# Two graph attention layers: ORs spread between the mask splits, a new order in chunk 0, operands of tiles 8 to 15 prepared in the last chunk, the last run closed in two halves

### Which function is being tuned?

```python
def setup_inputs(seed=0):
    ...
        x = -0.000929 + 1 * jax.random.normal(jax.random.fold_in(_gk, 1), (4096, 128), jnp.float32)
        _a = jax.random.bernoulli(jax.random.fold_in(_gk, 2), 0.000976562, (4096, 4096))
        _a = jnp.logical_or(_a, jnp.swapaxes(_a, -1, -2))
        _a = jnp.logical_or(_a, jnp.eye(4096, dtype=bool))
    ...

def reference(x, adj, L0_gnn_W, L0_gnn_a, L1_gnn_a):
    def _L0_gnn_ref(h, adj, W, a):            # H = 4 heads, D = 32
        Wh = (h @ W).reshape(N, H, D)
        s_src = jnp.einsum('nhd,hd->nh', Wh, a_src)
        s_dst = jnp.einsum('nhd,hd->nh', Wh, a_dst)
        e = s_src[:, None, :] + s_dst[None, :, :]
        e = jnp.where(e >= 0, e, ALPHA * e)
        e = jnp.where(adj[:, :, None] > 0, e, NEG_INF)
        attention = jax.nn.softmax(e, axis=1)
        h_prime = jnp.einsum('ijh,jhd->ihd', attention, Wh)
        return jax.nn.elu(h_prime.reshape(N, H * D))
    def _L1_gnn_ref(x, adj, a):
        x_tan = _logmap0(x)                   # arctanh(norm) * x / norm
        wh1 = x_tan @ a[:D]
        wh2 = x_tan @ a[D:]
        e = jax.nn.leaky_relu(wh1 + wh2.T, ALPHA)
        scores = jnp.where(adj > 0, e, NEG_INF)
        attention = jax.nn.softmax(scores, axis=1)
        x_tan_prime = attention @ x_tan
        return _proj(_expmap0(x_tan_prime))   # tanh(norm) * v / norm, norm held below 1
    x = _layernorm(x + _L0_gnn_ref(x, adj, L0_gnn_W, L0_gnn_a), axis=-1)
    x = _layernorm(x + _L1_gnn_ref(x, adj, L1_gnn_a), axis=-1)
    return x
```

### What was edited?

It has four parts. The ORs of layer two, before in a clump of six or seven behind the splits of each run, go one by one before and behind the closing and behind each split; their three buffers lie elsewhere, since operand groups 1 and 2 now take the columns of two heads each. In chunk 0 VectorE's comparison for the next unit comes behind the AND of this one, the casts of a head are done together, and the third quarter is turned ahead of unit 5 in place of unit 4, with quarter 2 taken by ScalarE one unit later. Operand group 1 (tiles 8 to 15) is prepared within units 25 to 30 of the last chunk, in which the steps ahead of it come three units or more earlier, and the order between the layers is new. The last run is evacuated, closed and stored two tiles at a time.

```diff
--- before.py
+++ after.py
@@ -191,11 +191,28 @@
         quarter = adj_tiles[:, :, :].rearrange("p (k b) n -> p k (b n)", k=2)
         late = adj_tiles[:, :, :].rearrange("p a n -> p (a n)")
-        moving_flat = moving[:, :, :, :].rearrange("p t h w -> p (t h w)")
-        def moving1(g):
-            flat = late[:, 0:2 * GT * W1].bitcast(BF16) if g == 0 else moving_flat[:, (g - 1) * GT * W1:g * GT * W1]
-            return flat.rearrange("p (t w) -> p t w", w=W1)
+        late_operands = late[:, 0:2 * GT * W1].bitcast(BF16).rearrange("p (t w) -> p t w", w=W1)
+        last_operands = moving[:, PARTS * GT:T, :, :].rearrange("p t h w -> p t (h w)")
+        def operand1(g, k, side):
+            if g == 0:
+                return late_operands[:, k, side * PARTS * K1:(side + 1) * PARTS * K1]
+            if g == NG - 1:
+                return last_operands[:, k, side * PARTS * K1:(side + 1) * PARTS * K1]
+            return moving[:, PARTS * k:PARTS * (k + 1), 2 * (g - 1) + side, 0:K1]
+        def three(ap):
+            return ap if len(ap.shape) == 3 else ap.rearrange("p (q k) -> p q k", q=PARTS)
+        def moving_part(g, side, q):
+            if g == 0:
+                return late_operands[:, :, (side * PARTS + q) * K1:(side * PARTS + q + 1) * K1]
+            if g == NG - 1:
+                return last_operands[:, :, (side * PARTS + q) * K1:(side * PARTS + q + 1) * K1]
+            return moving[:, 0:PARTS * GT, 2 * (g - 1) + side, 0:K1].rearrange("p (t q) k -> p t q k", q=PARTS)[:, :, q, :]
...
@@ -230,8 +247,7 @@
             mean_var=of_ring(RT, 2).rearrange("p (t k) -> p t k", k=2))
         seen = of_ring(CHECK).bitcast(I32)
         low_bits = of_ring(CHECK // 16).bitcast(I32)
-        free = (NG - 1) * GT * W1
-        check_in = [moving_flat[:, free + n * 2 * CHECK:free + (n + 1) * 2 * CHECK].bitcast(I32) for n in range(3)]
+        check_in = [of_ring(CHECK).bitcast(I32), first_part[:, 0:CHECK].bitcast(I32), second_part[:, 0:CHECK].bitcast(I32)]
         CB = len(check_in)
         s_rows1 = s_rows[:, 0, :].rearrange("p (y i) -> p y i", y=2)
...
                 self.inv_std = inv_std
                 self.asked, self.given, self.ready = sems(f"{name}_asked", f"{name}_given", f"{name}_ready")
                 self.stored = sems(f"{name}_stored0", f"{name}_stored1")
-            def dve(self, step, v, e):
-                dve, y = step.engine, e % 2
-                raw2, raw, scratch, norm, gain, big, root = (self.small[:, k, :] for k in range(7))
-                work, result = self.work, self.result[:, y, :, :]
+                self.turns, self.answers, self.stores = 0, 0, [0, 0]
+            def dve(self, step, v, e, lo=0, hi=RT):
+                dve, y, tiles = step.engine, e % 2, hi - lo
...
-            def act(self, act, e):
+            def act(self, act, lo=0, hi=RT):
...
-            def store(self, sp, e):
-                sp.wait_ge(self.ready, e + 1)
-                sp.dma_start(out_rows[:, e * (RT // 2):(e + 1) * (RT // 2), :], paired(self.result[:, e % 2, :, :]))\
+            def store(self, sp, e, lo=0, hi=RT):
+                self.stores[e % 2] += 1
+                sp.wait_ge(self.ready, sum(self.stores))
+                sp.dma_start(out_rows[:, (e * RT + lo) // 2:(e * RT + hi) // 2, :], paired(self.result[:, e % 2, lo:hi, :]))\
                     .then_inc(self.stored[e % 2], 16)
...
             h, g = divmod(u, UH)
             if g == 0:
                 wait_s(dve, c, u)
-            if g + 1 < UH and not ON_ACT[c * U + u + 1]:
+            compare_next = g + 1 < UH and not ON_ACT[c * U + u + 1]
+            if compare_next and (c > 0 or h > 0):
                 dve_compare(dve, c, u + 1)
             below = below_slot(c, u).bitcast(I32)
             m = masks[:, c % 2, :].bitcast(I32)[:, g * (JU * C // 4):(g + 1) * (JU * C // 4)]
@@ -585,6 +607,8 @@
                 dve.wait_ge(below_ready, above_count(c, u + 1))
                 wait_above_slot(dve, c, u)
                 dve.tensor_tensor(above_slot(c, u).bitcast(I32), m, below, ALU.bitwise_xor).then_inc(unit_ready, 1)
+            if compare_next and c == 0 and h == 0:
+                dve_compare(dve, c, u + 1)
         def pe_unit(pe, c, u):
...
         def weigh_group(dve, g):
-            sides = early_sides if g == 0 else late_sides
+            sides = early_sides if g < 2 else late_sides
             js = slice(g * GT, (g + 1) * GT)
             for b in range(2):
-                if g > 1:
+                if g % 2 == 1:
                     dve.wait_ge(moving1_ready, 2 * g)
                 dve.tensor_tensor(sides[b][:, :, 0:F], feat[:, js, :], over((above_w1, below_w1)[b][:, js], GT, F), ALU.mult)
                 dve.tensor_copy(sides[b][:, :, F:K1], (above_d1, below_d1)[b][:, js].rearrange("p (t o) -> p t o", o=1))\
                     .then_inc(cast1_asked, 1)
-        def moving_part(g, b, q):
-            return moving1(g)[:, :, (b * PARTS + q) * K1:(b * PARTS + q + 1) * K1]
         def take_high1(dve, g):
-            sides = early_sides if g == 0 else late_sides
+            sides = early_sides if g < 2 else late_sides
             for b in range(2):
                 dve.wait_ge(cast1_given, 4 * g + b + 1)
                 dve.tensor_tensor(sides[b], sides[b], moving_part(g, b, 0), ALU.subtract).then_inc(cast1_asked, 1)
         def take_middle1(dve, g):
-            sides = early_sides if g == 0 else late_sides
+            sides = early_sides if g < 2 else late_sides
             for b in range(2):
                 dve.wait_ge(cast1_given, 4 * g + 2 + b + 1)
                 dve.tensor_tensor(moving_part(g, b, 2), sides[b], moving_part(g, b, 1), ALU.subtract)\
                     .then_inc(moving1_ready, 1)
         def round_part1(act, g, q):
-            sides = early_sides if g == 0 else late_sides
+            sides = early_sides if g < 2 else late_sides
             for b in range(2):
...
-        def evacuate_run(dve, e):
-            for t in range(RT):
+        def evacuate_run(dve, e, lo=0, hi=RT):
+            for t in range(lo, hi):
...
-        def finish_run(step, e):
+        def finish_run(step, e, lo=0, hi=RT):
-            dve.wait_ge(pair_taken, (e + 1) * RT)
-            mine = slice(e * RT, (e + 1) * RT)
+            dve.wait_ge(pair_taken, e * RT + hi)
+            mine = slice(e * RT + lo, e * RT + hi)
...
-            fast_closing.dve(step, attended1, e)
+            fast_closing.dve(step, attended, e, lo, hi)
...
                 fast_closing.store(sp, NR - 2)
                 sp.wait_ge(odd_ready, 1)
                 sp.dma_start(odd_row[0:1, :], odd[:, 7:8]).then_inc(odd_in, 16)
-                fast_closing.store(sp, NR - 1)
+                fast_closing.store(sp, NR - 1, 0, RT // 2)
+                fast_closing.store(sp, NR - 1, RT // 2, RT)
                 fast_closing.all_stored(sp)
             @block.gpsimd
@@ -889,6 +913,7 @@
                         pool.wait_ge(check_done, k - CB + 2)
                     if k == 0:
                         pool.wait_ge(kept, 16 * NC)
+                        pool.wait_ge(factors_asked, 2)
                     pool.dma_start(check_in[k % CB], kept_flat[k // (CHECKS // NC), :, (k % (CHECKS // NC)) * CHECK:
                                                                (k % (CHECKS // NC) + 1) * CHECK]).then_inc(check_loaded[k % CB], 16)
...
                 for c in range(NC):
                     for u in range(U):
-                        if c == 0 and u in (0, 2, 4):
-                            turn_quarter(pe, u // 2 + 1)
+                        if c == 0 and u in (0, 2, 5):
+                            turn_quarter(pe, {0: 1, 2: 2, 5: 3}[u])
                         for q in groups_at(c, u):
                             turn_group(pe, c + 1, q)
...
                                 act.wait_ge(kept, c * 16)
                             take_group(act, c + 1, q)
                         if c == 0:
-                            if u in (1, 3, 5):
-                                round_part(act, u // 2 + 1, 0)
-                            if u in (2, 4, 6):
-                                round_part(act, u // 2, 1)
-                            if u == 2:
+                            if u in (2, 3, 4):
+                                round_part(act, u - 1, 0)
+                                round_part(act, u - 1, 1)
+                            if u == 3:
                                 act.wait_ge(scores_out, 16)
                                 take_quarter(act, 2)
                             if u == 4:
@@ -1039,42 +1063,46 @@
                         if c > 0 and u == 4:
                             elu_exp(act, c - 1)
                         if c == NC - 1:
-                            if u == 18:
+                            if u == 15:
                                 act.wait_ge(roots_asked, 1)
```

(136 more changed lines are left out.)

32 lines of the change are left out of this document (17 added, 15 removed).

### What does the profiler show before the change?

How to read it: one execution, slowest core, us unless ns; L and a number is a source line. 1 busy time by engine, 2 the same in 40 slices (tenths; PEclk the granted TensorE clock), 3 DMA queues, 4 the chain that set the end, 5 groups by cost and what they waited for, 6 DMA issues and landing times.

```text
span 974.0 us, 24352 instructions
## 1 busy us (share of the span) xinstructions
PE 856.1 (88%) x10868; PEld 698.2 (72%) x10868; DVE 769.9 (79%) x1312; ACT 674.0 (69%) x789; POOL 43.3 (4%) x80
## 2 busy tenths in 40 slices
PE   8468999989999899999998994899999999879890
PEld 6467999989999899999997952455555555445450
DVE  3857898899988999889976897868565858575865
ACT  3868988888999879999889864873845444426101
POOL 2200000000000000000000000000000010100000
PEclk9879999999999999999999997899999899989995
DMA  8988278704568036040301040202032424241320
GB/s 143 172 83 207 61 72 95 223 23 48 68 75 229 24 38 75 25 196 24 104 9 24 2 152 1 87 23 98 11 109 71 168 81 158 95 159 43 104 87 13
DMA packets 41906, 84.66 MB, mean 87 GB/s; under 512 B 6211, under 2 KB 31173, under 8 KB 41157
## 3 DMA queue, kind: packets, MB, share of 16 engines
q0 software_dynamic: 12416, 33.56, 23.7%
q1 hardware_dynamic: 29380, 49.50, 14.4%
HBM read 112.27 MB, written 21.12 MB: 137 GB/s over the span
## 4 chain that ended last, share of the span: by engine, by line
PE 51%; DVE 27%; ACT 14%; issue 4%; DMA 3%; SPq 0%; DVEq 0%; ACTq 0%
PE bank L610 32%; PE bank L982 9%; ACT masks L692 9%; PE bank L969 6%; DVE ring L558 4%; DVE ring L577 3%; DMA moving<-masks_kept 3%; ACT ring L545 2%; PE bank L461 2%; ACT masks L448 2%; DVE ring L735 1%; DVE ring L587 1%; DVE ring L716 1%; DVE ring L581 1%; ACT moving L498 1%
## 5 line engine op out<-in xcount | busy, mean ns | idle before, releaser
L610 PE MATMUL bank<-moving,ring 128*128 128x99 bf16 (+1 forms) x6400 | 460.5, 220 | 11.6 <-DVE ring L587 7.9
L610 PEld LDWEIGHTS bank<-moving,ring 128*128 128x128 fp8e4 x6400 | 390.3, 98 | 15.3 <-DVE ring L587 8.8
L545 ACT ACTIVATE ring<-s_rows,scores 128x1024 fp8e4<-128x1024 f32 x356 | 377.5, 1142 | 15.6 <-PE bank L610 14.2
L610 PE MATMUL bank<-moving,masks 128*128 128x99 bf16 x1792 | 241.5, 209 | 28.5 <-DVE ring L577 17.2
L610 PEld LDWEIGHTS bank<-moving,masks 128*128 128x128 fp8e4 x1792 | 175.9, 98 | 30.9 <-DVE ring L577 18.1
L982 PE MATMUL bank<-moving,masks 128*128 128x387 bf16 x1152 | 195.9, 328 | 0.0
L982 PEld LDWEIGHTS bank<-moving,masks 128*128 128x128 fp8e4 x1152 | 112.9, 98 | 79.4 <-issue 0.5
L692 ACT ACTIVATE masks<-s_rows,adj_tiles 128x512 fp8e4<-128x512 f32 x256 | 157.8, 709 | 0.1
L336 ACT ACTIVATE ring<-ring 128x4 f32<-128x4 f32 x24 | 4.9, 205 | 190.1 <-DVE ring L292 157.2
L577 DVE SCALAR_TENSOR_TENSOR ring<-ring,masks 128x1024 int32<-128x1024 int32 x89 | 108.4, 1219 | 4.7 <-ACT ring L545 4.7
L587 DVE TENSOR_TENSOR ring<-masks,ring 128x1024 int32<-128x1024 int32 x72 | 88.2, 1225 | 26.3 <-PE bank L610 24.6
(11 more groups left out here) (179 smaller groups left out, 604.5 us busy)
## 6 DMA issues: line engine op xcount, KB each, us to landing
masks_kept<-masks SPq DMA_DIRECT2D x4, 4096.0 KB, 18.3
masks<-masks_kept SPq DMA_DIRECT2D x8, 2048.0 KB, 12.0
moving<-masks_kept POOLq DMA_DIRECT2D x32, 512.0 KB, 5.0
adj_tiles<-in_adj_dram POOLq DMA_DIRECT2D x24, 512.0 KB, 8.3
s_rows<-score_rows SPq DMA_DIRECT2D x14, 512.0 KB, 5.8
adj_tiles<-in_adj_dram POOLq DMA_DIRECT2D x16, 256.0 KB, 15.3
feat<-in_x_dram SPq DMA_DIRECT2D x4, 512.0 KB, 5.7
values_kept<-masks SPq DMA_DIRECT2D x1, 2048.0 KB, 14.3
```

Of the source, the lines that this page charges most:

```text
L545: last = act.activation(j_tile(below, k), s_rows[:, h % 2, :], ACT.Sign, bias=scores[:, g * JU + k, h:h + 1], saturate=False)
L610: last = pe.matmul(bank[b][:, at + lo:at + hi], mask, moving[:, j, h, lo:hi], start=first, stop=(j == T - 1), skip_group_check=True)
```

### What were the times without the change?

| what | us |
|---|---|
| time, median of 3 (lowest to highest) | 972.5 (971.72 to 977.3) |
| the profiled execution: time / span | 975.74 / 974.0 |
| TensorE busy (share) | 856.1 (88%) |
| VectorE busy (share) | 769.9 (79%) |
| ScalarE busy (share) | 674.0 (69%) |
| mean granted clock of TensorE, share of full speed | 0.956 |

### Faster or slower?

Faster: a run takes 3.7% less time than it did.

The changed kernel takes 937.62 us, median of 4 runs (936.31 to 938.95), against 973.09 us (971.72 to 977.3) for the kernel before: a ratio of 0.9632, 95% interval 0.9603 to 0.9661, or 35.5 us between the medians. The forecast was 934 us, 925 to 948. The profiled execution took 937.41 us, span 935.6 us.

The account below looks back on a forecast made before the run. The prediction took TensorE to bound the second layer, with the loss lying between its runs. Its terms, 25 + 7 - 2 + 5 + 3.7 = 39 us off 972.5, gave 934 us, 8 in 10 between 925 and 948.

Parts of the forecast that it names:

- Stops at the start of the runs: Second layer, between runs: all four TensorE stops go, 20.5 us plus some 5 us of slower matmuls, 25 us saved.
- The danger that was named: Second layer: spread ORs still wait for loads, delaying closings and splits; near 985 us; slower by over 1%: 0.02.
- Between the layers: Between the layers: VectorE no longer does tiles 8 to 15 there, so the stage ends about 7 us earlier.
- Last chunk: Last chunk: takes in the 7.3 us of work on tiles 8 to 15, giving 1 to 2 us back.
- Chunk 0: Chunk 0: second unit starts at once, then the next quarter's load holds it; about 5 us of 14.3 saved.
- Tail: Tail: closing the last run over two tiles, first half under the last matmuls, saves 3.7 us of 14.3.

### Why the forecast of 934 us held, and where its terms were off

The forecast was 39 us less than before, from five terms, and 35.5 us less was measured, 937.6 us against 973.1. The main cause of the gain is that VectorE's bitwise ORs over the kept masks no longer stand in a clump between the last mask split of a run and the evacuation of the next run's banks. With the ORs alone put back behind the splits, the changed kernel took 969.45 us (ratio to before 0.9936 where the change has 0.9632), and with the ORs alone spread, the kernel before took 949.62 us (ratio 0.9715, 27.8 us). VectorE's timeline of the kernel before shows the longest of the four clumps, from the end of the last split to the evacuation:

```profile
840.88 1.23 DVE L708 TENSOR_TENSOR masks<-masks 128x1024 int32<-128x1024 int32 x1
842.02 3.88 DVE L735 TENSOR_TENSOR ring<-ring,moving 128x1024 int32<-128x1024 int32 x3
847.53 1.23 DVE L735 TENSOR_TENSOR ring<-ring,moving 128x1024 int32<-128x1024 int32 x1 [1.63 <-DMA moving<-masks_kept]
849.86 2.56 DVE L735 TENSOR_TENSOR ring<-ring,moving 128x1024 int32<-128x1024 int32 x2 [1.10 <-DMA moving<-masks_kept]
855.95 1.23 DVE L735 TENSOR_TENSOR ring<-ring,moving 128x1024 int32<-128x1024 int32 x1 [3.53 <-DMA moving<-masks_kept]
857.09 3.82 DVE L716 TENSOR_REDUCE ring<-bank 128x129 f32<-128x387 f32 x8
```

These ORs (L735, seven of them) fill 15.2 us, 6.3 us of it waits for loads, and TensorE, done with its run, stood still 10.11 us until the first banks were evacuated (L716).

- **Stops at the start of the runs, forecast 25 us: right in its mechanism, somewhat small.** The argument was that TensorE stood still four times, 20.5 us, because VectorE was in a clump of ORs when it should have evacuated, and that the matmuls behind a stop ran slower, some 5 us. From the second run to the last matmul, 325.2 us became 296.7, and 298.1 with the ORs alone spread in the kernel before: the stops cost 27.1 us, 20.5 us of standing still and 6.6 us of slower matmuls. The mechanism was put to a harder test: with the same ORs still in clumps of six that fill 10.4 us, two of each six waiting for their loads, but ahead of the splits, that stretch took 296.7 us too and the kernel 936.61 us. So the place decides: ahead of the four splits of one run VectorE of the kernel before only waits for ScalarE's signs, 9.8 us (2.66, 2.32, 2.42 and 2.42), which is room for a clump; behind the last split TensorE waits for VectorE.
- **The danger that was named, that spread ORs would still wait for their loads: it did not come.** VectorE stood idle for loads ahead of the ORs 15 times, 18.2 us, in the kernel before, and never in the kernel after.
- **What the forecast left out of this term.** Besides the stops (20.5 us) and the slower matmuls behind them, each tile of 64 matmuls got shorter, from 10.65 to 10.60 us, which is 1.4 us over 28 tiles. Every kernel with the new layout of the operands shows it and none with the old one does, so the layout is the likely cause; it was not tried alone.
- **Between the layers, forecast 7 us: 5.9 us, right in kind.** The forecast was that VectorE, with the operands of tiles 8 to 15 prepared before, would have the last group ready some 7 us earlier, and that TensorE would still stand still there, some 14 us, because the third operand group now comes later. It stood still 11.3 us instead of 19.0, and that stage went from 65.8 to 59.9 us. With only the group of tiles 8 to 15 moved back behind the last chunk it took 65.7 us, so nearly all of the gain comes from that group and not from the rest of the new order.
- **Last chunk, forecast 2 us lost: 2.5 us lost, but the reason given failed, and the size was right by luck.** The forecast put it down to the work on tiles 8 to 15 inside the chunk (124.9 us became 127.4). With that work taken out of the chunk again it still took 128.0 us. The rows show another reason: ahead of the last head's first matmul TensorE waits 2.21 us for the evacuation of the head before, where the kernel before has 0.30 us, and ahead of the third head's 1.03 us (before 0.30 us). The long one follows from a step of the first operand group that now comes ahead of the evacuation and waits 3.82 us for ScalarE's cast. All steps of that group come three units or more earlier; in the three traces with the old places the chunk took 123.4 to 125.7 us, in the five with the new ones 127.4 to 129.2 us. Putting those steps alone back was not tried.
- **Chunk 0, forecast 5 us: some 3 us or less, the term that was most too high.** Within the first head the traces show 61.5 us before and 56.7 after, which looks like the forecast; but the first unit started 3.6 us later in the trace after (41.1 against 37.5 us), as a load of the adjacency landed later, and part of the gain is only time made up after a late start. To the end of the first head it is 99.0 against 97.8 us, to the last chunk 434.4 against 431.5, and with only chunk 0 in its old order the changed kernel took 940.11 us, ratio 0.9662 (0.964 to 0.9683) against 0.9632 (0.9603 to 0.9661): about 3 us, not clear of zero. The forecast said that the second unit (a unit is an eighth of a head) would start at once, in place of one of the two waits of 7 us for VectorE, and that a load would then hold TensorE. The second unit did start at once, but two waits for VectorE of 7.08 and 7.44 us came back ahead of the fifth and seventh units, while a load held TensorE for nothing in this trace and for 0.5 to 2.3 us in three others of that order; what went are three shorter waits, 4.6 us in all.
- **Tail, forecast 3.7 us: 3.7 us, by the condition it named.** The tail went from 23.7 to 20.0 us. The forecast asked whether VectorE would be free for the first half; the flag, which VectorE makes from the ORs ahead of this closing, was done at 901.7 us, 28.4 us into the last run, and the first half was closed at 914.5 us, as the third tile's banks were evacuated from 914.46 us on and the fourth's at 915.90 us behind an idle time of only 0.41 us: it fitted with that margin. Halves without the spread ORs made the kernel slower, 978.64 against 976.55 us: the flag then ended at 946.5 us and the second half waited for the first until 959.2. So this part has its worth only together with the ORs: the tail was 26.0 us (26.4 in the changed kernel) with halves and clumped ORs, 23.6 us with spread ORs and a whole run, and 20.0 us with both.
- **The sum.** By the traces the terms are 28.5 + 5.9 - 2.5 + 3.7 for the four stages, and 2.8 us up to the last chunk (434.4 to 431.5 us), together 38.4 us, the difference of the two spans (974.0 and 935.6). The medians differ by 3 us less; the profiled execution of before, at 975.74 us, was 2.7 us above its median, and the one of after, at 937.41 us, was at its own. That the sum came so close to the forecast is in part luck: the first term was 3.5 us too small, and the terms of chunk 0, between the layers and in the last chunk together 3.8 us too favourable.

The two kernels' rows show why the matmuls behind a stop are slower. The rows are, for a stretch of before and the same one of after, the length, busy time and count of TensorE, its weight loads, VectorE, ScalarE and GpSimd, then the granted clock, DMA share and GB/s; first the kernel before:

```profile
838.00:848.00 10.00, 10.00 (x61) 5.68 (x59) 6.50 (x6) 1.59 (x3) 1.59 (x3) 1.00 0.28 77
848.00:858.00 10.00, 0.06 (x1) 0.00 (x0) 5.26 (x6) 0.00 (x0) 2.12 (x4) 0.67 1.04 382
858.00:861.00 3.00, 2.83 (x9) 1.33 (x10) 2.97 (x8) 0.00 (x0) 0.00 (x0) 0.50 1.06 386
861.00:871.00 10.00, 10.00 (x59) 5.77 (x58) 8.94 (x27) 2.98 (x4) 0.00 (x0) 0.97 0.08 30
```

Then the kernel after:

```profile
848.00:858.00 10.00, 10.00 (x62) 5.85 (x61) 7.23 (x7) 10.00 (x18) 1.06 (x2) 1.00 0.43 132
858.00:861.00 3.00, 3.00 (x20) 1.73 (x18) 1.72 (x2) 3.00 (x6) 0.53 (x1) 1.00 0.32 64
```

In the 3 us behind the stop of 10.1 us the granted clock is 0.50, the 1.2 GHz level, and 9 matmuls run where 20 run at 1.00. The Trainium skill, "TensorE: Matmul & The Clock Gate", section "What's actually happening", says that "the default state is throttled, and activity releases the throttle"; these rows agree, with 0.50 right behind the stop and 0.97 in the 10 us after it.

Why a late OR stops another engine is the order of VectorE's list. The Trainium skill, "PSUM — Partial Sum Buffer", section "Engine vs sequencer instructions", states that VectorE's queue is strict first in, first out. The traces agree: while ORs waited for loads (1.63, 1.10 and 3.53 us in the clump above), the evacuation behind them did not pass, although tiles were done.

### What carries over to other kernels?

Side work costs by its place in an engine's list, as long as its length and its waits fit into the idle time there: put it where the engine waits for a helper, and not in a clump between the last thing that waits for the helper and the first thing that the bottleneck waits for. Moving other work earlier has the same risk: a step that waits for a helper holds up every evacuation behind it. Splitting a closing so that its first half hides under the last matmuls pays only if the engine is free by then; count what stands ahead of it up to that moment, as two halves in a row are longer than one whole. A gain that is read inside a stretch whose start floats with a DMA should be counted from a fixed point ahead of it.

### What did the runs show of the hardware that was not expected?

- Matmuls whose moving operand lies in three pieces of 129 columns, 792 elements apart, were not slower than with 387 columns in one piece. The 48 matmuls of a tile that read `moving` took 8.10 us in all kernels with the new layout and 8.15 us in those with the old one, though two thirds of the new ones read pieces; the 16 that read `adj_tiles`, whose layout stayed, took 2.82 to 2.83 us in both, wherever no stop stood ahead of them.
- With the same code ahead of it, the first unit started at 37.5 us in one kernel and at 42.7 in another (37.1 to 42.7 over all eight traces), since the second quarter of the adjacency (the four quarters are 16 DMAs of 256 KB) landed at different times; the DMA share was 1.08 in the kernel before between 30 and 45 us. A single trace can't size a change of 5 us in that stretch.
